# Score rows grouped by head, second-layer input loaded by batch, and score products issued by kind

### Which function is being tuned?

```python
# x, ctx: (8, 128, 512); H = 16 heads, M = 4 superposed parts, dk = 8
def proj(x, W, bias):
    y = (x @ W.T + bias).reshape(b, s, H, dk, M)
    return transpose(y, (0, 2, 1, 3, 4))
interfere = lambda x: x + 0.1 * amp[0] * einsum('bhsdi,hij->bhsdj', x, interference)
qh, kh, vh = (interfere(proj(...)) for q of layernorm(x), k and v of ctx)
scores = einsum('bhqdm,bhkdm->bhqkm', qh, kh) / sqrt(dk)
weights = softmax(scores, axis=3)
out = einsum('bhqkm,bhkdm->bhqdm', weights, vh)
x = x + out.reshape(b, s, 512) @ Wo.T + bo
h = silu(layernorm(x) @ W_gate.T) * (layernorm(x) @ W_up.T)     # 1376 hidden columns
return x + h @ W_down.T
```

### What does the change do?

- The stacked rows are regrouped: each group of 32 rows holds one head of every four (head 4u + q in group q), with all four superposed parts beside each other. The weights' columns, the bias, the scratch, the maxima and the shift rows follow.
- A head's scores without the maximum go to one bank. A step issues its eight products without the maximum, then its eight with it; no wait stands between halves.
- x2 is stored and loaded by batch: batches 0 to 2 at step 45, batch 3 at step 50. The second block of weights is loaded at step 52 (was 50), the first is split from step 53 (was 50).

```diff
-LOADS = (49, 50, 57, 60, 67, 69, 73)
-SPLITS = ((50, 55, 56), (57, 58, 59), ...)
-X2_LOAD = 49
+LOADS = (49, 52, 57, 60, 67, 69, 73)
+SPLITS = ((53, 55, 56), (57, 58, 59), ...)
+X2_LOADS = (45, 45, 45, 50)
...
-        scr = nc.dram_tensor("stack_scratch", [2, 2, M, PARTS, DK, H, S], ...)
-        x2d = nc.dram_tensor("x2_scratch", [2, P, KB, B * S], ...)
+        scr = nc.dram_tensor("stack_scratch", [2, 2, ROWGROUPS, PARTS, DK, GROUPS, M, S], ...)
+        x2d = nc.dram_tensor("x2_scratch", [2, B, P, KB, S], ...)
...
-            Kst.append(sb(f"Kst{i}", [P, H, S], F32R))
+            Kst.append(sb(f"Kst{i}", [P, GROUPS, M, S], F32R))
...
+        def turned(w, cols):
+            if w == VW:
+                return cols.rearrange("p (m d h) -> p m d h", m=M, d=DK)
+            return cols.rearrange("p (y u m) -> p y u m", u=GROUPS, m=M)
+        def mixed_columns(w, cols):
+            if w == VW:
+                return cols.rearrange("p (h d m) -> p m d h", h=H, d=DK)
+            return cols.rearrange("p (u y m) -> p y u m", u=GROUPS, m=M)
...
-            def load_x2(half):
-                for p in range(2):
-                    sp.dma_start(x2[half][p][:, :, :].bitcast(F32), x2d[p, :, :, half * TOK:half * TOK + TOK]
+            def load_x2(b):
+                half, t = divmod(b, TOK // S)
+                sp.wait_ge(x2_written, 32 * (b + 1))
+                for p in range(2):
+                    sp.dma_start(x2[half][p][:, t, :, :].bitcast(F32), x2d[p, b]).then_inc(x2_in[half], 16)
...
-                        dve.tensor_reduce(mx[:, 2 * k:2 * k + 2, 2 * i:2 * i + 2],
-                                          PS[:, k, :].rearrange("p (m h t) -> p m h t", m=2, h=2),
+                        dve.tensor_reduce(mx[:, 2 * i + k, :], PS[:, k, :].rearrange("p (m t) -> p m t", m=M),
...
-                for half in range(2):
+                for m in range(M):
                     if first:
                         Q, K = Qst[slot(b)], Kst[slot(b)]
-                        if half:
-                            pe.wait_ge(a_half, g + 1)
                         for h in range(2):
-                            for bank in range(2):
-                                r0 = SLOT * (2 * bank + half)
-                                last = pe.matmul(PS[:, bank, (2 * half + h) * S:(2 * half + h + 1) * S],
-                                                 Q[r0:r0 + RROWS, 2 * i + h, :], K[r0:r0 + RROWS, 2 * i + h, :],
-                                                 start=True, stop=True, tile_position=(r0, 0))
-                        last.then_inc((a_half, a_ready)[half], 1)
+                            u, q = divmod(2 * i + h, ROWGROUPS)
+                            last = pe.matmul(PS[:, h, m * S:m * S + S], Q[SLOT * q:SLOT * q + RROWS, u, m, :],
+                                             K[SLOT * q:SLOT * q + RROWS, u, m, :],
+                                             start=True, stop=True, tile_position=(SLOT * q, 0))
+                        if m == M - 1:
+                            last.then_inc(a_ready, 1)
+                for m in range(M):
                     if second:
                         Q, K = Qst[slot(c)], Kst[slot(c)]
-                        if half:
-                            pe.wait_ge(b_half, e + 1)
                         for h in range(2):
-                            for bank in range(2):
-                                r0 = SLOT * (2 * bank + 1 - half)
-                                last = pe.matmul(PS[:, 2 + bank, (2 * (1 - half) + h) * S:(2 * (1 - half) + h + 1) * S],
-                                                 K[r0:r0 + SROWS, 2 * k + h, :], Q[r0:r0 + SROWS, 2 * k + h, :],
-                                                 start=True, stop=True, tile_position=(r0, 0))
-                        last.then_inc((b_half, b_ready)[half], 1)
+                            u, q = divmod(2 * k + h, ROWGROUPS)
+                            last = pe.matmul(PS[:, 2 + h, m * S:m * S + S], K[SLOT * q:SLOT * q + SROWS, u, m, :],
+                                             Q[SLOT * q:SLOT * q + SROWS, u, m, :],
+                                             start=True, stop=True, tile_position=(SLOT * q, 0))
+                        if m == M - 1:
+                            last.then_inc(b_ready, 1)
```

More of the change, by code:

```diff
@@ L27 @@
 GROUPS = H // 4
+ROWGROUPS = H // GROUPS
 RING = 3
@@ L68 @@
 UP = ((59, 60), (63, 64), (68,), (71,), (74,))
-LOADS = (49, 50, 57, 60, 67, 69, 73)
-SPLITS = ((50, 55, 56), (57, 58, 59), (60, 65, 66), (66, 67, 68), (70, 71, 72), (75, 75, 75), (76, 76, 76))
-X2_LOAD = 49
+LOADS = (49, 52, 57, 60, 67, 69, 73)
+SPLITS = ((53, 55, 56), (57, 58, 59), (60, 65, 66), (66, 67, 68), (70, 71, 72), (75, 75, 75), (76, 76, 76))
+X2_LOADS = (45, 45, 45, 50)
 def slot(b):
@@ L136, in plan @@
                 place(t + LAST[name], name, b)
-    place(X2_LOAD, "x2_load", 0)
+    for b, g in enumerate(X2_LOADS):
+        place(g, "x2_load", b)
     for j, g in enumerate(LOADS):
@@ L193, in build @@
         sem = lambda n: ctx.enter_context(nc.semaphore(n))
-        scr = nc.dram_tensor("stack_scratch", [2, 2, M, PARTS, DK, H, S], F32, kind="Internal").ap()
-        x2d = nc.dram_tensor("x2_scratch", [2, P, KB, B * S], F32, kind="Internal").ap()
+        scr = nc.dram_tensor("stack_scratch", [2, 2, ROWGROUPS, PARTS, DK, GROUPS, M, S], F32, kind="Internal").ap()
+        x2d = nc.dram_tensor("x2_scratch", [2, B, P, KB, S], F32, kind="Internal").ap()
         x1d = nc.dram_tensor("x1_scratch", [B, S, D], F32, kind="Internal").ap()
@@ L218, in build @@
         cL = [sb(f"cL{i}", [P, KB, S], F32R) for i in range(2)]
-        kqH = [sb(f"kqH{w}", [P, M, S], F32R) for w in range(2)]
-        kqL = [sb(f"kqL{w}", [P, M, S], F32R) for w in range(2)]
+        kqH = [sb(f"kqH{w}", [P, ROWGROUPS, S], F32R) for w in range(2)]
+        kqL = [sb(f"kqL{w}", [P, ROWGROUPS, S], F32R) for w in range(2)]
         flat = lambda t: t[:, :, :].rearrange("p k t -> p (k t)")
@@ L232, in build @@
         for i in range(2):
-            Kst.append(sb(f"Kst{i}", [P, H, S], F32R))
-            Qst.append(sb(f"Qst{i}", [P, H, S], F32R))
+            Kst.append(sb(f"Kst{i}", [P, GROUPS, M, S], F32R))
+            Qst.append(sb(f"Qst{i}", [P, GROUPS, M, S], F32R))
         prep = ExitStack()
@@ L243, in build @@
         prep.close()
-        Kst.append(sb("Kst2", [P, H, S], F32R))
-        Qst.append(sb("Qst2", [P, H, S], F32R))
+        Kst.append(sb("Kst2", [P, GROUPS, M, S], F32R))
+        Qst.append(sb("Qst2", [P, GROUPS, M, S], F32R))
         PT = [sb(f"PT{i}", [P, 2, 4, S]) for i in range(PTN)]
@@ L266, in build @@
         rstd = sb("rstd", [P, 1])
-        mx = sb("mx", [P, M, H])
-        nm = sb("nm", [P, 2, M, 4], F32R)
+        mx = sb("mx", [P, H, M])
+        nm = sb("nm", [P, 2, 4, M], F32R)
         nmT = [sb(f"nmT{i}", [2 * M * 4, S], F32R) for i in range(2)]
@@ L286, in build @@
         x2 = [None, None]
-        x2[0] = [sb(f"x2{p}0", [P, KB, TOK], F32R) for p in "HL"]
+        x2[0] = [sb(f"x2{p}0", [P, TOK // S, KB, S], F32R) for p in "HL"]
         fin = [[sb(f"fin{i}{k}", [P, D]) for k in range(3)] for i in range(2)]
@@ L291, in build @@
         block_of_weights(4, range(2))
-        x2[1] = [sb(f"x2{p}1", [P, KB, TOK], F32R) for p in "HL"]
+        x2[1] = [sb(f"x2{p}1", [P, TOK // S, KB, S], F32R) for p in "HL"]
         block_of_weights(4, range(2, 6))
@@ L318, in build @@
             sem(n) for n in ("a_ready", "max_ready", "b_ready", "exp_ready", "v_ready", "reg_ready")]
-        a_half, b_half = sem("a_half"), sem("b_half")
         x1_in = [sem(f"x1_in{i}") for i in range(4)]
@@ L383, in load_weights @@
                 sp.dma_start(fin[j % 2][2][0:mj, :], WdT[j * P:j * P + mj, :]).then_inc(ffw_in[j % 2], 16)
-            def load_x2(half):
+            def load_x2(b):
+                half, t = divmod(b, TOK // S)
+                sp.wait_ge(x2_written, 32 * (b + 1))
                 for p in range(2):
-                    sp.dma_start(x2[half][p][:, :, :].bitcast(F32), x2d[p, :, :, half * TOK:half * TOK + TOK]
-                                 ).then_inc(x2_in[half], 16)
+                    sp.dma_start(x2[half][p][:, t, :, :].bitcast(F32), x2d[p, b]).then_inc(x2_in[half], 16)
             for g in steps:
@@ L403, in _ @@
                         if b >= 2:
-                            sp.wait_ge(stack_in[w][(b - 2) % RING], 16 * M * ((b - 2) // RING + 1))
+                            sp.wait_ge(stack_in[w][(b - 2) % RING], 16 * ROWGROUPS * ((b - 2) // RING + 1))
                         for part, src in enumerate(((kqH, kqL, kqH), (kqH, kqH, kqL))[w]):
-                            sp.dma_start(scr[w, b % 2, :, part].rearrange("m d h t -> (d h) m t"),
+                            sp.dma_start(scr[w, b % 2, :, part].rearrange("q d u m t -> (d u m) q t"),
                                          src[w][:, :, :].bitcast(F32)).then_inc(stack_written[w], 16)
@@ L418, in _ @@
```

(47 more changed lines are left out.)

### Where does the old version spend its time?

The page is one execution under the profiler, slowest core; times in us unless marked ns, Lnnn a source line. Parts: engine busy times, 40 slices in busy tenths (PEclk is TensorE's granted clock), DMA queues, the critical chain, the costliest instruction groups (busy, mean ns, idle before and its releaser), DMA issues. The chain is left out here.

```text
span 475.9 us, 9138 instructions
## 1 busy us (share of the span) xinstructions
PE 432.9 (91%) x3596; PEld 332.5 (70%) x3596; DVE 268.1 (56%) x523; ACT 171.0 (36%) x373; POOL 56.0 (12%) x98
## 2 busy tenths in 40 slices
PE   4878689999999999999099999999999999999997
PEld 4775556677777777767066766777887888888875
DVE  3665467777888887885156874666452223331222
ACT  2342115554545555554136555434241111111110
POOL 6001022111211222121011200000000000000000
PEclk9999879899999999999559999999999999999999
DMA  7567487665677677557922512448602000500002
GB/s 227 193 151 173 129 180 171 143 167 143 169 194 166 172 162 196 150 156 195 318 61 76 154 44 67 140 134 289 180 0 90 1 0 1 176 2 0 1 0 88
DMA packets 68394, 60.20 MB, mean 126 GB/s; under 512 B 7200, under 2 KB 56352, under 8 KB 66816
## 3 DMA queue, kind: packets, MB, share of 16 engines
q1 hardware_dynamic: 66304, 59.08, 45.9%
q0 software_dynamic: 2048, 0.54, 0.6%
HBM read 38.09 MB, written 20.97 MB: 124 GB/s over the span
## 5 line engine op out<-in xcount | busy, mean ns | idle before, releaser
L716 DVE TENSOR_REDUCE mx<-PS 128x4 f32<-128x512 f32 x128 | 82.4, 685 | 36.2 <-PE PS L916 35.2
L553 ACT ACTIVATE PT<-PS 128x512 f32<-128x512 f32 x128 | 69.5, 595 | 89.8 <-PE PS L927 89.8
L916 PE MATMUL PS<-Kst,Qst 24*128 24x128 f32 x512 | 58.5, 307 | 21.5 <-DVE mx L716 14.0
L916 PEld LDWEIGHTS PS<-Kst,Qst 24*128 24x128 f32 x512 | 40.0, 192 | 54.4 <-issue 25.3
L509 POOL DMA_DIRECT2D Qst<-nmT x64 | 36.8, 579 | 184.2 <-ACT nmT L518 184.0
L927 PE MATMUL PS<-Qst,Kst 26*128 26x128 f32 x512 | 57.8, 305 | 0.3
L693 DVE SCALAR_TENSOR_TENSOR cin<-xin,PS 128x512 f32<-128x512 f32 (+1 forms) x22 | 15.1, 688 | 59.3 <-ACT xin L538 59.2
L927 PEld LDWEIGHTS PS<-Qst,Kst 26*128 26x128 f32 x512 | 39.3, 189 | 2.8 <-issue 1.5
L946 PE MATMUL PS<-PT,Vpad 128*32 128x128 f32 x1024 | 39.4, 285 | 0.4 <-ACT reg L560 0.4
L538 ACT ACTIVATE xin<-PS 128x512 f32<-128x512 f32 (+1 forms) x22 | 13.1, 598 | 66.3 <-PE PS L852 64.3
L852 PE MATMUL PS<-x2H,gH 128*128 128x512 f32 (+1 forms) x88 | 35.1, 399 | 1.1 <-DVE kq L701 0.7
(11 more groups left out here) (124 smaller groups left out, 794.4 us busy)
## 6 DMA issues: line engine op xcount, KB each, us to landing
stack_scratch<-kqH SPq DMA_DIRECT2D x32, 256.0 KB, 3.0
Kst<-stack_scratch SPq DMA_DIRECT2D x32, 192.0 KB
Qst<-stack_scratch SPq DMA_DIRECT2D x32, 192.0 KB
stack_scratch<-kqL SPq DMA_DIRECT2D x16, 256.0 KB, 3.2
fin<-in_WgT_dram SPq DMA_DIRECT2D x10, 256.0 KB, 3.6
fin<-in_WuT_dram SPq DMA_DIRECT2D x10, 256.0 KB, 3.8
fin<-in_WdT_dram SPq DMA_DIRECT2D x10, 256.0 KB, 4.8
xin<-in_x_dram SPq DMA_DIRECT2D x8, 256.0 KB, 6.3
```

What stands on the lines that cost most here:

```text
L553: act.activation(PT[e % PTN][:, k, :, :], PS[:, 2 + k, :].rearrange("p (c t) -> p c t", c=4), ACT.Exp, scale=DK ** -0.5).then_inc(exp_read ...
L716: dve.tensor_reduce(mx[:, 2 * k:2 * k + 2, 2 * i:2 * i + 2], PS[:, k, :].rearrange("p (m h t) -> p m h t", m=2, h=2), AX.X, ALU.max, negat ...
L916: last = pe.matmul(PS[:, bank, (2 * half + h) * S:(2 * half + h + 1) * S], Q[r0:r0 + RROWS, 2 * i + h, :], K[r0:r0 + RROWS, 2 * i + h, :], ...
```

### What were the times without the change?

| | us |
|---|---|
| median of 3 runs | 476.69 (475.81 to 478.29) |
| the profiled execution's own time | 477.74 |
| its span | 475.9 |
| PE (TensorE) busy | 432.9, 91% |
| PEld (weight load) busy | 332.5, 70% |
| DVE (VectorE) busy | 268.1, 56% |
| ACT (ScalarE) busy | 171.0, 36% |
| POOL (GpSimd) busy | 56.0, 12% |

### What happened to the run time?

New time over old: 0.956, so faster.

The kernel after takes 455.3 us (median of 4 runs, 453.81 to 459.26) against 476.78 us before (475.81 to 478.29). The ratio is 0.956, with a 95% interval of 0.949 to 0.963. The profiled execution took 453.81 us, with a span of 452.0; it was the fastest of the four, so the two profiled spans lie 23.9 us apart and the two medians 21.5.

What follows compares the result with a forecast made beforehand. The prediction took TensorE to set the pace in the score steps and a stall behind second-layer transfers to cost time at the end of attention. 476.7 - 17 (transfers) - 7 (scores) = 453 us, range 444 to 464.

Steps and rivals of the forecast that it cites:

- That TensorE sets the pace in the steps: Steps that issue scores: TensorE sets the pace, busy 97.84 of the 100 us from 100 to 200, VectorE 81.71.
- What the scores save: Score products of each step: 0.65 to 0.86 us instead of 0.93; 0.13 us saved on each of 64 steps, 8 us.
- keeps only two row groups busy at a time: Score products: the change removes the wait of about 0.2 us between halves, but only two row groups work at once.
- return to a row group: Score products on TensorE: 0.11 us as seen, 0.17 at half the clock; half of that, 0.08, taken as bound at full clock.
- That part of the gain turns into waits for VectorE: Score steps: some of the 8 us gained may become waits for VectorE, so 7 us in all was taken.
- That nearly all of the stall and of its low clock comes back, 17 us: End of attention, second-layer transfers: nearly all of 12.6 us of TensorE standing still plus 5 us afterwards returns, 17 us.
- the second term: Low clock from 240 to 252 us: 90 products take 11.76 us where they would take 7; 5 us counted as returning.
- The forecast's way to slower: Score steps: products do not overlap, sixteen need about 1.9 us, one more on each of 64 steps, 524 us; slower 0.04.

### Why the forecast held, and where two of its steps missed

The forecast was 453 us, with a range of 444 to 464, and the kernel took 455.3. That the total was so close is in part luck, because two errors went opposite ways: it took 7 us from the scores and 17 from the transfers. Between the two profiled spans 11.8 us were gained in steps 50 to 56, where the transfers act, and 12.1 elsewhere (1.7 of these before step 16, where the kernels differ by as much without a known cause). A step is one pair of heads; a block is the sixteen score products of a step, eight without the maximum and eight with it.

**The main cause.** Two parts share the gain nearly equally. With the new plan of transfers alone the kernel took 465.0 us, with the new scores alone 463.8, against 477.3 for the kernel before. The plan (three batches of x2 loaded earlier, the second weights and the first split later) removes a stall in which the first weights of the second layer, queued behind 2 MB of x2, held ScalarE for 12.1 us, then VectorE, then TensorE. The scores lose the wait between their two halves, and a block of sixteen products takes 0.62 us instead of 0.93. With the new layout and plan kept and the halves and waits put back, the block is 0.93 us again and the kernel takes 464.2, about as long as with the plan alone: the layout by itself gains nothing, it serves to leave the waits out. The three moves of the plan were not separated. With the new scores and x2 stored and loaded by batch, but the old steps for all transfers, ScalarE still waited 12.5 us, so the batches by themselves do not end the stall.

**That TensorE sets the pace in the steps: right.** It was busy for 97.84 us of 100 before and for 96.72 after.

**What the scores save: mechanism right, size wrong, by a wrong picture.** The forecast said that the wait goes, but that only two row groups stay busy, so that eight pairs of products need 0.43 to 0.66 us plus a tail of 0.2, in all 0.65 to 0.86; it took 0.13 us a step, 8 in all, and 7 after waits for VectorE. The block measured 0.62, 0.31 less than before. The step that failed is "keeps only two row groups busy at a time". The two kinds sit on different pairs of row groups, and the trace shows all four at work: the first load of the second kind starts 0.03 us after the first of the first. Eight products of one kind alone take 0.59 us, sixteen of both 0.62. With the kinds issued in turn the kernel took 452.8 us, within the scatter of the kernel after, so the order of issue is of no account. The Trainium skill, "TensorE: Matmul & The Clock Gate", section "Part 3: Packing small matmuls — row/col tiling", says that loads of weights overlap products on other row groups. The trace agrees: a load for the second kind starts at 199.25 us, beside products of the first that run from 199.23. The same section says that products start and end in strict program order. The recorded starts differ from that: products of the second kind, issued behind eight of the first, start at 199.25, ahead of the first kind's later ones at 199.39. The reader of the second kind's results starts only 0.09 us behind that of the first. The measurement decides.

A second slip went the other way: return to a row group was put at 0.08 us, by halving 0.17 us at 1.2 GHz, and it is 0.11 us at 2.4 GHz in either kernel. A row of the kernel before had already shown 0.11 (200.42 to 200.53), and it should have been used as it stood. With it the forecast's own picture gives 8 × 0.11, or 0.88 us, plus the tail, which is longer than the 0.93 of before. So the forecast's upper bound for the block lay below 0.93 only by this slip, and its lower end of 0.43 us has no row behind it.

**That part of the gain turns into waits for VectorE: right, but more of it than allowed.** The block is 0.31 us shorter and a step from 16 to 50 only 0.23 (7.70 / 34). From 100 to 200 us TensorE's transposes of `kq` wait 3.3 us for VectorE, where it was 0.7 before; that is some 0.09 on each of about 30 steps. The forecast allowed 1 us for this, in all; 0.08 on each of 34 steps is 2.7.

**That nearly all of the stall and of its low clock comes back, 17 us: too much.** Steps 50 to 56 gave 11.8. The forecast added 12.6 us of wait and 5 of low clock. Of the first, 10.6 came back: the step that held the wait took 4.75 us instead of 15.37. Steps 51 to 56, where the low clock was, gave only 1.2 (18.33 instead of 19.52). The step that failed is the second term, that the low clock goes with the wait. Three batches of x2 now stand ahead of the residual's input (the rows of x that are added to the attention's output) in the queue, and that input took 9.7 us to land; VectorE waited 2.1 us for it, TensorE stood idle for 1.70 us, and its clock was at 1.2 GHz from about 218 to 231 us. With these batches issued two steps later, behind that input, it landed in 7.8 us, the wait and the low clock are gone and the kernel took 450.5 us: steps 50 to 56 gave 16.4 us against the kernel before, near the 17 forecast, though some of that is the scores'. That the batches' place caused the loss is shown; the chain from the wait to the clock is a reading of the trace. With the plan of transfers alone the clock also fell, for about 7 us, and there TensorE had not stood idle for more than 0.53 us. The Trainium skill, "DMA: Bandwidth & Descriptors", section "Queues, rings and completion order", says that on each DMA engine descriptors are consumed in ring order; the input that took 9.7 us behind the batches and 7.8 ahead of them agrees with that.

**The two parts are not quite independent.** The plan gave steps 50 to 56 14.0 us with the old scores and 11.8 with the new. With the halves' waits put back, so with slow scores again, these steps took 20.20 us instead of 23.08. A likely reason is that the same transfers have less time to land when steps are shorter: with the old scores the residual's input took 9.2 us and VectorE waited 0.5, with the new ones it took 9.7 and VectorE waited 2.1.

**The forecast's way to slower**, products that do not overlap at 0.11 us each, did not come: sixteen took 0.62 us, in rounds of four that lie 0.11 us apart.

### What carries over to other kernels?

Where products are packed into row groups, lay the rows out so that each group writes to a bank of its own; then they need no wait between them, and here leaving it out was worth 0.3 us in a block of 0.93. Judge overlap by the row groups that the neighbouring instructions use together, not by those of one loop. When a load is moved ahead to end one wait, read which small transfer then stands behind it: here 1.5 MB of loads ahead of a 256 KB input, instead of behind it, cost 4.8 us.

### What did the runs show of the hardware?

- Products issued behind eight others on other row groups are recorded as starting 0.02 to 0.03 us after the first of those, and alternate with them in rounds of 0.11 us.
- Return to a row group took 0.11 us at 2.4 GHz. At 1.2 GHz the first return of a block took 0.16 to 0.17 us (238.57 to 238.74 before, 218.58 to 218.74 after) and the later ones 0.21 to 0.22 (218.74, 218.96, 219.17 after). The first is not doubled at half the clock, and the later ones are.
- The granted clock fell to 1.2 GHz within an idle stretch of TensorE of 1.70 us and stayed there for some 13 us. It also fell, for about 7 us, with the plan of transfers alone, where no idle stretch ahead of it was longer than 0.53 us, and it stayed at 2.4 GHz in the kernel with x2 two steps later, where one lasted 1.08 us. So the longest idle stretch does not decide it. Why the clock from 50 to 75 us differs between kernels (0.59 to 0.86) is not shown, nor how much of the 4.5 us by which the start of step 16 varies comes from it.
